# A graph network's edge attribute term as one fp32 matmul of 32 rows per tile, in place of three bf16 matmuls on split parts

**Trace summary.** How to read it: one execution, slowest core, us unless ns; L and a number is a source line. 1 busy time by engine, 2 the same in 40 slices (tenths; PEclk the granted TensorE clock), 3 DMA queues, 4 the chain that set the end, 5 groups by cost and what they waited for, 6 DMA issues and landing times.

```text
span 9264.2 us, 305137 instructions
## 1 busy us (share of the span) xinstructions
PE 6756.1 (73%) x103650; PEld 5661.0 (61%) x103650; DVE 6335.3 (68%) x24530; ACT 3147.4 (34%) x7253; POOL 6769.3 (73%) x6813
## 2 busy tenths in 40 slices
PE   3444444444488888888888888888878888888887
PEld 2343333333367776777657777777766776777775
DVE  7777777767766666666666666666666666666666
ACT  3334334433333333333333333333324333333333
POOL 6777777777367777777757777777776777777773
PEclk8666666666666666666776666666667667666667
DMA  3111111111111111111111111111111111111111
GB/s 66 40 39 40 40 39 39 39 40 39 39 38 36 35 36 36 35 35 36 35 36 36 35 36 36 35 35 36 35 32 41 35 36 35 35 35 36 36 35 46
DMA packets 423383, 349.00 MB, mean 38 GB/s; under 512 B 243053, under 2 KB 301325, under 8 KB 423055
## 3 DMA queue, kind: packets, MB, share of 16 engines
q0 software_dynamic: 212992, 220.23, 11.7%
q1 hardware_dynamic: 210319, 127.86, 5.2%
HBM read 307.59 MB, written 40.00 MB: 38 GB/s over the span
## 4 chain that ended last, share of the span: by engine, by line
POOL 66%; issue 25%; DVE 4%; PE 3%; DMA 2%; DVEq 1%; POOLq 0%; ACT 0%; SPq 0%; ACTq 0%
POOL rows_raw L456 66%; DMA rows_raw<-x_ext,idx 1%; PE ps L828 1%; PE ps L814 1%; DVE shared L1017 1%; PE ps L801 1%; DVEq L1354 1%; PE ps L731 1%; DMA idx<-in_src_cols 0%; DVE fwd L1064 0%; DVE x_t_raw L1069 0%; POOLq L322 0%; DVE p_raw L1008 0%; DVE shared L997 0%; POOLq L1349 0%
## 5 line engine op out<-in xcount | busy, mean ns | idle before, releaser
L456 POOL DMA_INDIRECT rows_raw<-q_table,idx x4992 | 4870.4, 976 | 1549.3 <-issue 1520.5
L1280 DVE TENSOR_TENSOR agg_raw<-agg_raw,ps 128x128 f32 x4992 | 1403.2, 281 | 1352.1 <-PE ps L876 794.2
L913 PE MATMUL ps<-w_e,edge_f 51*128 51x64 bf16 x14976 | 1550.2, 221 | 1019.1 <-ACT hot_t L678 1011.9
L917 PE MATMUL ps<-shared,hot_t 128*128 128x64 bf16 x29952 | 2245.9, 225 | 0.0
L456 POOL DMA_INDIRECT rows_raw<-x_ext,idx x1664 | 1812.4, 1089 | 582.2 <-issue 530.4
L876 PE MATMUL ps<-shared 128*128 128x64 bf16 x29952 | 1823.2, 226 | 21.5 <-DVE agg_raw L1280 20.4
L917 PEld LDWEIGHTS ps<-shared,hot_t 128*128 128x128 bf16 x29952 | 1527.2, 116 | 379.2
L913 PEld LDWEIGHTS ps<-w_e,edge_f 51*128 51x128 bf16 x14976 | 834.2, 107 | 1442.3 <-ACT hot_t L678 1098.7
L876 PEld LDWEIGHTS ps<-shared 128*128 128x128 bf16 x29952 | 1648.0, 123 | 24.4 <-DVE agg_raw L1280 24.1
L678 ACT COPY hot_t<-ps 128x512 bf16<-128x512 bf16 x2496 | 1376.6, 580 | 652.3 <-PE ps L892 645.4
L1269 DVE TENSOR_SCALAR shared<-iota,relc 128x256 bf16<-128x256 bf16 x5016 | 1470.9, 293 | 0.0
(11 more groups left out here) (164 smaller groups left out, 5260.2 us busy)
## 6 DMA issues: line engine op xcount, KB each, us to landing
rows_raw<-q_table,idx POOLq DMA_INDIRECT x4992
edge_f<-e_parts SPq DMA_DIRECT2D x312, 192.0 KB
rows_raw<-x_ext,idx POOLq DMA_INDIRECT x1664
e_parts<-x_t_raw SPq DMA_DIRECT2D x104, 192.0 KB, 2.1
x_t_raw<-in_edge_t SPq DMA_DIRECT2D x104, 128.0 KB
q_table<-shared SPq DMA_DIRECT2D x75, 128.0 KB, 2.0
idx<-in_src_cols SPq DMA_DIRECT2D x416, 8.0 KB
x_ext<-xs_t SPq DMA_DIRECT2D x2, 1617.0 KB, 21.0
```

The costliest lines, as they stand in the source:

```text
L456: nc.gpsimd.indirect_dma_start(dest[:, b, t, :], None, table, IndirectOffsetOnAxis(ap=idx[:, b, t:t + 1], axis=0)).then_inc(s, 16)
L913: nc.tensor.matmul(o, edge_f[0:KE, b, h * H + t, :], w_e3[0:KE, s, :], start=(s == 0), stop=False)
L917: last = nc.tensor.matmul(o, hot_t[:, p % 2, tt, j * PART:(j + 1) * PART], win[:, H * (q % 2) + t, j * PW + s * D:j * PW + (s + 1) * D], s ...
L1280: v.tensor_tensor(a, a, agg_slot(tau)[:, :, 0:D], ALU.add).then_inc(s_acc, 1)
```

**Timings so far.**

| | us |
|---|---|
| median of 3 runs | 9282.65 (9276.76 to 9285.06) |
| span of the profiled execution | 9264.2 |
| GpSimd busy | 6769.3 (73%) |
| TensorE matmul busy | 6756.1 (73%) |
| VectorE busy | 6335.3 (68%) |
| ScalarE busy | 3147.4 (34%) |

**Task.**

```python
# attention
e = leaky_relu(el[src] + er[dst]); m = segment_max(e, dst)
ex = exp(e - m[dst]); den = segment_sum(ex, dst)
rst = segment_sum(z[src] * (ex / den[dst])[:, None], dst)
x = layernorm(x + elu(rst))
# three message layers, h = x at the start
for l in range(3):
    m_in = concatenate([h[dst], h[src], edge_attr], axis=1)      # 64 + 64 + 16
    m = relu(m_in @ msg_w[l] + msg_b[l])
    agg = segment_sum(m, dst)
    h = relu(concatenate([h, agg], axis=1) @ upd_w[l] + upd_b[l])
out = layernorm(x + h)
```

**Modification.** The input holds the attributes transposed, in fp32, with a row of ones and 15 rows of zeros. The layers load 32 rows of it for a chunk, and one fp32 matmul of 32 rows makes the edge term. The splitting of attributes and weights, the store to DRAM and the memset of the ones go. The second buffer of the edge rows lies in `x_t_raw`, which the node phase uses too, so its first load in a layer waits for that phase. Lines with # name the place.

```diff
-KE = 3 * DE + 3
-WR = 64
-N_WE = 9
+WR = 32
...
-        e_parts = nc.dram_tensor("e_parts", (3 * DE, TILES * PART), BF16).ap()
...
-        edge_f = sb("edge_f", [WR, 2, K, PART], BF16)
+        edge_raw = sb("edge_raw", [WR, K * PART])
...
+        edge_f = [edge_raw[:, :].rearrange("p (t e) -> p t e", t=K),
+                  x_t_raw[0:WR, 0:K * PART].rearrange("p (t e) -> p t e", t=K)]
...
 # SyncE, attention stage (load0), for each 16 tiles
-                    if not first:
-
-                        sp.wait_ge(s_erest, i * 2 + (b - 1))
-                    sp.dma_start(e_in[:, b, :], e_flat[:, ds((i * 2 + b) * EW, EW)]).then_inc(s_ein[b], 16)
-                    if not first:
-                        store_parts(i - 1, b)
...
 # SyncE, node(n)
+                if not (isinstance(n, int) and n == 0):
+                    sp.wait_ge(s_pre, n * (16 * ITERS))
+                sp.dma_start(w_e_sb[:, :], w_e[ds(n * WR, WR), :]).then_inc(s_we, 16)
...
 # SyncE, edge(layer), load
                         if not first:
 
                             sp.wait_ge(s_pre, g * 16 + (8 * b - 8))
+                        elif b == 1:
+
+                            past = held(sp, layer * PH)
+                            sp.wait_ge(s_pq, past + PH)
+                            sp.wait_ge(s_keep, past + PH)
                         cols = ds((i * 2 + b) * (K * PART), K * PART)
-                        sp.dma_start(edge_f[0:3 * DE, b, :, :].rearrange("p t e -> p (t e)"), e_parts[:, cols]
+                        sp.dma_start(edge_f[b].rearrange("p t e -> p (t e)"), edge_t[:, cols]
                                      ).then_inc(s_edge[b], 16)
...
 # ScalarE, iter0
-                    act.wait_ge(s_ein[b], i * 16 + 16)
-                    if not first:
-                        act.wait_ge(s_eout[b], i * 16)
-                    nc.scalar.copy(e_out[:, b, 0, :], e_in[:, b, :]).then_inc(s_ehi, 1)
...
-                    act.wait_ge(s_erest, i2 + (b + 1))
-                    nc.scalar.copy(e_out[:, b, 1, :], e_rest[:, b, :]).then_inc(s_emid, 1)
...
 # TensorE, edge(layer), for each tile
-                                for s in range(3):
-                                    nc.tensor.matmul(o, edge_f[0:KE, b, h * H + t, :], w_e3[0:KE, s, :],
-                                                     start=(s == 0), stop=False)
+                                nc.tensor.matmul(o, edge_f[b][:, h * H + t, :], w_e_sb[:, :],
+                                                 start=True, stop=False)
...
 # VectorE, iter0: before the wait for the gathered rows, and after the two scans
-                    if prev:
-                        edge_lo(i2, b - 1)
-
...
-                    dve.wait_ge(s_ehi, i2 + (b + 1))
-                    v.tensor_tensor(e_rest[:, b, :], e_in[:, b, :], e_out[:, b, 0, :], ALU.subtract
-                                    ).then_inc(s_erest, 1)
...
 # VectorE, node(n): the nine operations L1174 to L1184 that split the weights go
...
 # host: the inputs
-    w_e[:, 0:3 * DE] = np.tile(mw[:, 2 * D:], (1, 3, 1))
-    w_e[:, 3 * DE:KE] = mb[:, None]
+    w_e[:, 0:DE] = mw[:, 2 * D:]
+    w_e[:, DE] = mb
+    edge_t = np.zeros((WR, TILES * PART), ef.dtype)
+    edge_t[0:DE, 0:E] = ef.T
+    edge_t[DE] = 1
```

More of the change, by code:

```diff
@@ L84, in build @@
 def build(nc, x, src_cols, dst_cols, dst_flat, dst_first, dst_last, edge_t, attn_l, attn_r,
-          w_ij, w_e, w_u, b_u, masks, out):
+          w_ij, w_e, w_u, b_u, out):
     ds = bass.ds
@@ L138, in build @@
         w_e_sb = sb("w_e_sb", [WR, D])
-        w_e_rest = sb("w_e_rest", [WR, D])
-        w_e_part = sb("w_e_part", [WR, 3, D], BF16)
-        w_e3 = sb("w_e3", [WR, 3, D], BF16)
         w_u_sb = sb("w_u_sb", [PART, D])
         b_u_sb = sb("b_u_sb", [D, 1])
-        mask = sb("mask", [WR, 4])
         p_rest = sb("p_rest", [PART, GB, D])
@@ L236, in build @@
         s_dstrow = [sem(f"s_dstrow{b}") for b in range(2)]
-        s_ein = [sem(f"s_ein{b}") for b in range(2)]
-        s_eout = [sem(f"s_eout{b}") for b in range(2)]
-        s_ehi, s_erest, s_emid, s_elo = (sem(f"s_e_{k}") for k in ("hi", "rest", "mid", "lo"))
         s_rows0 = [sem(f"s_rows0_{b}") for b in range(2)]
@@ L302, in build @@
         block = ctx.enter_context(nc.Block())
-        N_XIN, N_IN = 3, 5
+        N_XIN, N_IN = 3, 4
         CH0 = 42
@@ L342, in _ @@
             sp.dma_start(last_i, dst_last).then_inc(s_in, 16)
-            sp.dma_start(mask[:, :], masks).then_inc(s_in, 16)
-            e_flat = edge_t.rearrange("f (k e) -> (f k) e", k=PART // DE)
-            p_flat = e_parts.rearrange("(s f) (k e) -> (f k) s e", s=3, k=PART // DE)
             def load0(i, first):
@@ L360, in load0 @@
                                  ).then_inc(s_dstrow[b], 16)
-                    if not first:
-                        sp.wait_ge(s_erest, i * 2 + (b - 1))
-                    sp.dma_start(e_in[:, b, :], e_flat[:, ds((i * 2 + b) * EW, EW)]).then_inc(s_ein[b], 16)
-                    if not first:
-                        store_parts(i - 1, b)
[L368 to L372, removed]
             def load_weights(n):
                 sp.dma_start(w_ij_sb[:, :], w_ij[ds(n * D, D), :]).then_inc(s_w_in, 16)
-                sp.dma_start(w_e_sb[:, :], w_e[ds(n * WR, WR), :]).then_inc(s_w_in, 16)
                 sp.dma_start(w_u_sb[:, :], w_u[ds(n * PART, PART), :]).then_inc(s_w_in, 16)
@@ L386, in _ @@
             iterations(sp, ITERS, load0)
-            for b in range(2):
-                store_parts(ITERS - 1, b)
-            sp.wait_ge(s_iota, 2)
             sp.wait_ge(s_x1, 1)
             sp.dma_start(x1_dram, agg_raw[:, 0:NB * D]).then_inc(s_x1d, 16)
-            for b in range(2):
-                sp.wait_ge(s_eout[b], 16 * ITERS)
             def node(n):
@@ L449, in _ @@
             nc.gpsimd.iota(pidx_i[:, :], [[1, 1]], base=0, channel_multiplier=1).then_inc(s_iota, 1)
-            pool.wait_ge(s_iota, 1)
-            nc.gpsimd.memset(edge_f[32:WR, :, :, :], 1.0).then_inc(s_iota, 1)
             def gather(dest, table, b, lo, hi, s):
@@ L467, in gather0 @@
                     gather(rows0, x_ext, b, 0, K, s_rows0[b])
-            pool.wait_ge(s_iota, 2)
             pool.wait_ge(s_xe, 32)
@@ L787, in node @@
                 end = isinstance(n, int) and n == LAYERS
-                pe.wait_ge(s_w_in, n * 64 + 64)
+                pe.wait_ge(s_w_in, n * 48 + 48)
                 if not fresh:
@@ L921, in halves @@
                             last.then_inc(s_pre, 1)
-                pe.wait_ge(s_we, layer * N_WE + N_WE)
+                pe.wait_ge(s_we, layer * 16 + 16)
                 iterations(pe, ITERS, halves)
@@ L1018, in part_lo @@
                                 ).then_inc(s_wlo, 1)
[L1020 to L1024, removed]
             def iter0(i, first):
@@ L1125, in _ @@
             iterations(dve, ITERS, iter0)
-            edge_lo(2 * ITERS, -1)
             part_rest(2 * ITERS, -1)
@@ L1160, in _ @@
             v.memset(agg[:, NB:NBP, :], 0.0)
-            for s in range(2):
-                dve.wait_ge(s_eout[s], 16 * ITERS)
             layernorm(bulk_a, bulk_b, agg[:, 0:NB, :])
@@ L1168, in node @@
                 end = isinstance(n, int) and n == LAYERS
[L1169 to L1186, removed]
+                if end:
                     v.memset(p3_raw[:, NB * D:NBP * D], 0.0)
@@ L1376 @@
     w_e = np.zeros((LAYERS, WR, D), mw.dtype)
-    w_e[:, 0:3 * DE] = np.tile(mw[:, 2 * D:], (1, 3, 1))
-    w_e[:, 3 * DE:KE] = mb[:, None]
-    masks = np.zeros((WR, 4), np.float32)
-    masks[0:3 * DE, [0, 3]] = 1
-    for part in range(3):
-        masks[3 * DE + part, part] = 1
+    w_e[:, 0:DE] = mw[:, 2 * D:]
[3 more added lines that the diff above has]
+    edge_t[DE] = 1
     arrays = {
@@ L1389 @@
         "dst_last": tiles[:, -1][None],
-        "edge_t": np.concatenate([ef, np.zeros((pad, DE), ef.dtype)]).T,
+        "edge_t": edge_t,
         "attn_l": np.asarray(L0_gnn_attn_l)[None],
@@ L1397 @@
         "b_u": np.concatenate([np.zeros((1, D), ub.dtype), ub]).reshape((LAYERS + 1) * D, 1),
-        "masks": masks,
     }
```

**Predicted.** The prediction took GpSimd, with its back-to-back gathers, to bound the kernel in both places touched. Savings of 33, 3 and 6 us gave 9283 - 42 = 9241 us, range 9195 to 9275 us.

**Effect.** The edit cost 19.0% of the run time.

The kernel after takes 11041.02 us, the median of 4 runs (11037.45 to 11045.09), against 9279.7 us (median of 4) for the kernel before on the same chip: a ratio of 1.190, 95% interval 1.188 to 1.191. It is 19% slower, where a gain of 42 us was forecast.

What follows compares the result with a forecast made beforehand.

Steps and rivals of the forecast that it cites:

- The fp32 form should take no longer: Message layers, edge term: one fp32 matmul, priced at 0.27 us, takes no longer than three bf16 matmuls at 0.28 us.
- And this one has 64 columns: Message layers: the 0.27 us price came from fp32 matmuls of 128 columns; the edge matmul has only 64.
- Neither is on the gathers' path: Message layers: neither edge matmul nor larger edge load delays the gathers, which follow each other every 1.25 us.
- the larger load: Message layers: edge load of 256 KB in place of 192 KB for 16 tiles has 20 us to land in.
- The attention stage: Gathers held behind VectorE's scans, edge subtraction and split end earlier without the subtractions: 33 us and 3 us.
- The subtraction out of that run: Attention stage: the split starts 0.32 us earlier and the held gather ends so much earlier, 104 times, 33 us.
- the other subtraction: Attention stage: the subtraction at L1023, where a gather takes 0.97 in place of 0.94 us, gives 3 us.
- VectorE's split of the weights: Before each layer, on the path to the first transpose: its removal gives 2.1 us, three times, 6 us.
- The way to the slower side: Attention stage: VectorE 0.2 to 0.3 us earlier holds the next gather 0.9 us, 104 times; about 9335 us; slower 0.09.

**Why the prediction was wrong.**

**The main cause.** The prediction was a gain of 42 us; the kernel lost 1761 us, because TensorE, which had kept up with the gathers, became slower than they are, and it did so by two things together. In the low clock of 1.2 GHz the fp32 matmul of 32 rows takes 0.62 us a tile where three bf16 matmuls took 0.28, so that TensorE needs 1.58 us a tile against 1.25 us for a gather. And with so much of its time in matmuls of 32 rows TensorE stayed in that clock: the granted clock in the layers fell from 0.67 to 0.50, though TensorE was busy for 2463 of 2550 us. With the matmul put back to three bf16 ones on the kernel after, the time was 9254.7 us; with the fp32 matmul alone put into the kernel before, 11086.3 us. Thirteen bf16 matmuls of 128 rows in its place, as long as it in the low clock, left the clock at 0.91 in a stretch of the layers and the time at 9300.1 us; nine of 32 rows, again as long, left it at 0.50 and the time at 10905.2 us. So the longer work without the low clock cost little. The low clock without the longer work was not tried; by the 1.24 us a tile that TensorE needed there before, it should have cost little too.

**"The fp32 form should take no longer": the first step that failed.** The prediction took 0.27 us for an fp32 matmul from a group of four before the first layer (1.08 us for four of 64 rows and 128 columns), and set it beside 0.28 us for the bf16 group. The two rows stood at different clocks. The trace of the kernel before had both forms at both clocks (windows with the clock third from the end, then timelines):

```profile
2506.20:2507.40 1.20, 1.20 (x11) 1.00 (x10) 1.10 (x4) 0.76 (x2) 0.60 (x2) 1.00 0.38 96
4990.10:4992.60 2.50, 2.50 (x36) 2.12 (x34) 1.41 (x6) 0.60 (x2) 1.89 (x3) 0.50 0.11 26
4995.20:4996.50 1.30, 1.30 (x32) 1.17 (x29) 1.30 (x6) 0.00 (x0) 0.99 (x2) 1.00 0.15 25
2530.00:2533.00 3.00, 3.00 (x14) 2.32 (x13) 2.51 (x7) 1.17 (x3) 1.47 (x3) 0.50 0.17 44
...
4995.21 0.26 PE L913 MATMUL ps<-w_e,edge_f 51*128 51x64 bf16 x3
4995.40 0.35 PE L917 MATMUL ps<-shared,hot_t 128*128 128x64 bf16 x6
...
2530.60 2.08 PE L828 MATMUL ps<-w_ij_sb,x_t_raw 64*128 64x128 f32 x8
2532.61 1.06 PE L801 MATMUL ps<-ident,shared 128*64 128x128 f32 x4
```

The fp32 row was at 1.00, the bf16 row at 0.50. The same fp32 group at 0.50 took 2.01 us, 0.50 us for one matmul, and the bf16 group at 1.00 took 0.19 us (4995.21 to 4995.40). At either clock the fp32 matmul was the longer one. In the kernel after it took 0.62 us.

**"And this one has 64 columns": no discount.** The streamed columns are the smaller part. Cut into two matmuls of 32 columns, the same work took 0.99 us in place of 0.62: a load of the edge tile's 128 columns comes with each, and the second call added 0.37 us though no column was added. The Trainium skill, page "TensorE: Matmul & The Clock Gate", section "Weight-path perf modes — Fast Weight Load (FWL) and DoubleRow", has the fast load of 128 columns switched on only for types other than fp32. The measured prices agree with it: a further bf16 matmul of 32 rows, load and 64 columns, took 0.053 us in the low clock (nine took 0.59 us, three 0.27). But the trace records two loads and two matmuls for each fp32 matmul, and no run here parts a slower load from this doubling.

**The rows count too.** With 128 rows the same fp32 matmul took 0.45 us at clock 0.50 in place of 0.62. The Trainium skill, page "TensorE: Matmul & The Clock Gate", section "LDWEIGHTS (loading the stationary operand)", says that a load of 32 rows takes as long as one of 128. The traces agree: the two loads of an fp32 matmul took 0.50 us with 32 rows and 0.53 us with 128, and in bf16 one more matmul took 0.053 us with 32 rows and 0.054 with 128 (0.70 us for 13). At least part of what the rows cost sits where the number of rows changes. In the kernel after, a group of six bf16 matmuls of 128 rows took 0.43 us ahead of a group of 32 rows (5012.05 to 5012.48) and 0.31 us ahead of one of 128 rows (5013.09 to 5013.40). With 128 rows in the fp32 matmul they took 0.34 us ahead of either. The Trainium skill, page "TensorEngine Tiling (Array Packing)", section "Key Properties", says that a change of tiling mode drains TensorE; the 0.12 us between 0.43 and 0.31 agrees with it.

**"Neither is on the gathers' path": the second step that failed.** The prediction said that the edge matmul and the larger load would not delay the gathers, and took TensorE's room as given. In the trace of the kernel before, TensorE spent 2.48 us on two tiles at clock 0.50, 1.24 us each, as long as a gather: all its room came from the stretches at 1.00, a third of the time by the mean of 0.67. The prediction did not ask whether the change would leave those stretches. They went: in the trace of the kernel after, every one of the 4992 edge groups lies at 0.50. With 128 rows in place of 32 the fp32 kernel ran at 0.78 in the layers and took 9358.1 us.

**The attention stage: right in kind, smaller in size.** Once in 16 tiles a gather ran long and ended 0.83 us after VectorE's unbroken run of scans, edge subtraction and split; the prediction took it for held until then, and in the kernel after it still ended 0.84 us after that run. The subtraction out of that run was to end the held gather 0.32 us earlier, 33 us in all, and the other subtraction was to give 3 us. The held gather of one chunk went from 2.50 to 2.28 us, the gathers of the stage together from 1812.4 to 1783.1 us. The stage's last gather started 30 us earlier, and 24 us earlier with the bf16 matmuls put back (2375.0 against 2398.5). Of the 2 us that VectorE's split of the weights was to give before each layer, nothing shows ahead of the first one: from the last gather of the attention stage to the first of the layers it took 180 us, and 175 before. With the bf16 matmuls back, the rest of the change gave 26 us of the 42 forecast (15 to 38 by the interval). So the loads of 256 KB, the second buffer and its wait cost little; how the missing 16 us split among these steps stays open.

**The way to the slower side** that was named, a shift of VectorE against the gathers for 9335 us, did not come about: in the trace of the kernel after VectorE's multiplication of 1040 columns (1.24 us) still started 0.15 us behind the start of a gather (1516.54 against 1516.39).

**What to carry to other kernels.**

Before a matmul is priced from another row, read the granted clock of both rows; then ask what TensorE needs at 1.2 GHz in all, against the engine that sets the pace, since room that exists only at 2.4 GHz can go with the change. Where a matmul has few rows, try it padded to 128 with zero weights: here that took 0.17 us off an fp32 matmul in the low clock, and 1683 us off the kernel (11041.0 to 9358.1). It was still slower than three bf16 matmuls of 32 rows in its place (9254.7 us); three bf16 matmuls padded to 128 rows were not tried. An fp32 matmul with a fresh stationary tile of 128 columns and only 64 streamed paid 0.37 us of its 0.62 for being one more call, so fewer calls matter more than fewer columns.

**What the runs showed of the hardware that was not expected.**

- TensorE can be busy for 97% of 2550 us and have a granted clock of 0.50 all along. For equal time in the low clock (1.02 us a tile for the edge group and the six matmuls behind it), 13 bf16 matmuls of 128 rows had 0.91 and nine of 32 rows 0.50. The kernels with three and with nine bf16 matmuls of 32 rows for each tile change between 32 and 128 rows equally often for a tile, and the one with three had 0.65: the change of rows alone does not hold the clock down.
- A change from 128 to 32 rows has a price of its own: six bf16 matmuls of 128 rows took 0.12 us more ahead of a group of 32 rows than ahead of one of 128 rows, in the same trace and at the same clock of 0.50. The kernel before paid it as well, ahead of its groups of 51 rows (0.43 us, 4990.40 to 4990.83).
- In the kernel with 128 fp32 rows VectorE waited 1082.6 us at its add into the sums for nothing that the profile shows, against 316.9 us in the kernel after and 351.3 us in the one with 13 bf16 matmuls. Why the first took 9358 us and the last 9300 stays open. An instruction queue moved 531 packets and not 31 in the first, but another moved 1404 and not 37 in the last, so the packets alone do not explain it.
